# Four layers on one core: three modulations made in the combination of the experts, and five waits moved

### What is the reference?

```python
for L in range(4):
    mod = silu(L_c) @ L_wmod                       # 256 -> 6 * 256
    sa, ca, ga, sb, cb, gb = mod                   # shift, scale, gate for attention and for the ffn
    ga = (2 * (ga >= 0) - 1) * maximum(abs(ga), 0.25)     # gb likewise
    h = layernorm(x) * (1 + ca) + sa
    x = x + ga * attention[L](h)
    h = layernorm(x) * (1 + cb) + sb
    x = x + gb * ffn[L](h)
# ffn[0]: 32 experts, top 2 of 4 groups, top 4 experts, 64 slots per expert, late tokens dropped,
#         plus a shared expert; ffn[1], ffn[2]: silu(gate) * up, then down
```

### What was edited?

The Silu of all four conditioning vectors is made once, at the start. The combination makes the modulations of layers 1, 2 and 3, with the loads of their weights, and the two feed-forward blocks make none. The shared sums are taken ahead of the gathers, the gathers are awaited tile by tile, and the norm follows two tiles behind and not four. In the routing the order of the shared expert's parts changes on TensorE and VectorE. In the experts the last three weight loads wait for the third fetch of rows; a dropped token points at slot 0 and has weight 0, so that the buffer of gathered rows need not be cleared.

```diff
 # start: Silu of all layers at once
-        act.activation(self.core.sc[:], self.core.craw[:, self.layer, :], ACT.Silu).then_inc(self.s["sc"], 1)
+        act.activation(self.core.sc[:], self.core.craw[:], ACT.Silu).then_inc(self.s["sc"], 1)
...
     def products(self, pe):
-        pe.wait_ge(s["sc"], self.layer + 1)
+        pe.wait_ge(s["sc"], 1)
+        if self.layer:
+            pe.wait_ge(s["modc"], 2 * self.layer)
+            pe.wait_ge(s["gate"], 5 * self.layer - 3)
         pe.wait_ge(core.s_wmod, 16 * (self.layer + 1))
...
 # routing, TensorE
-            for n in range(KT * CHUNKS):
+            for n in range(2):
                 gate_up(n)
             pe.wait_ge(chosen_done, 1)
...
             last.then_inc(placed, 1)
+            for n in range(2, KT * CHUNKS):
+                gate_up(n)
+            pe.wait_ge(sigmoid_done, 1)
+            def count(i):
+                pe.wait_ge(which_done, i + 1)
...
+            count(0)
+            count(1)
             pe.wait_ge(hid_done, KT * CHUNKS)
-            pe.wait_ge(sigmoid_done, 1)
             for i in range(TILES):
...
                 last.then_inc(downed, 1)
-                pe.wait_ge(which_done, i + 1)
...
+                if i + 2 < TILES:
+                    count(i + 2)
 # routing, VectorE
-            for n in range(2):
-                hidden(n)
             g3 = gm[:, 0, :, :].rearrange("p t g -> p (t g)").rearrange("p (n a) -> p n a", a=1)
...
-            for n in range(2, KT * CHUNKS):
+            for n in range(2):
                 hidden(n)
             dve.wait_ge(placed, 1)
...
             for i in range(TILES):
+                if i == 3:
+                    for n in range(2, KT * CHUNKS):
+                        hidden(n)
 # experts
         def _(sp):
+            sp.wait_ge(rows_loaded[2], 16)
             for n in range(13, PAIRS):
                 sp.dma_start(wexp[n], A["l0_wexp"][n]).then_inc(loaded[3], 16)
...
-                    after(dve.tensor_scalar(late[:], pos4[:], float(CAP), DROPPED, ALU.is_ge, ALU.mult))
-                    after(dve.tensor_tensor(idx[:], slot[:].rearrange("p t k -> p (t k)"), late[:].rearrange("p t k -> p (t k)"), ALU.add))
+                    after(dve.tensor_scalar(early[:], pos4[:], float(CAP), None, ALU.is_lt))
+                    after(dve.tensor_tensor(idx[:], slot[:].rearrange("p t k -> p (t k)"), early[:].rearrange("p t k -> p (t k)"), ALU.mult))
...
-                if 6 <= q < 14:
-                    pool.wait_ge(downed, 5)
-                    pool.memset(picked[:, 4 * (q - 6):4 * (q - 6) + 4, :], 0.0).then_inc(cleared, 1)
-            pool.wait_ge(cleared, 8)
 # combination
-        mod = Modulation(core, 1, 6, 7)
+        mods = {layer: Modulation(core, layer, 6, 7) for layer in range(1, LAYERS)}
-        LAG = 4
+        LAG = 2
+        @block.sync
+        def _(sp):
+            mods[1].load_next(sp, A)
+            mods[2].load_next(sp, A)
...
         def _(pe):
-            mod.products(pe)
+            mods[1].products(pe)
+            mods[2].products(pe)
             for i in range(TILES):
                 norm.turn(pe, i, banks)
+                if i == 1:
+                    mods[3].products(pe)
...
         def _(dve):
-            mod.spread(dve)
+            mods[1].spread(dve)
             for i in range(TILES):
                 dve.tensor_tensor(shared[:, i, :], shared[:, i, :], core.gates[0][:, 1, :], ALU.mult).then_inc(step, 1)
                 n += 1
-                dve.wait_ge(step, n)
+            for i in range(TILES):
+                dve.wait_ge(step, i + 1)
                 dve.tensor_tensor(core.x[:, i, :], core.x[:, i, :], shared[:, i, :], ALU.add).then_inc(step, 1)
                 n += 1
-                dve.wait_ge(step, n)
-                if i == 1:
-                    mod.keep_cols(dve)
-                    mod.keep_rows(dve)
-                if i % 2 == 0:
-                    dve.wait_ge(gathered[i // 2], 2 * 16 * TOP)
+            dve.wait_ge(step, n)
+            for i in range(TILES):
+                for layer in range(1, LAYERS):
+                    if i == (None, 0, 3, 6)[layer]:
+                        mods[layer].keep_cols(dve)
+                        mods[layer].keep_rows(dve)
+                        if layer + 1 < LAYERS:
+                            mods[layer + 1].spread(dve)
+                dve.wait_ge(gathered[i], 16 * TOP)
 # end of attention 1
-            sp.wait_ge(mixed_done, STEPS)
-            sp.dma_start(core.wmod[:], A["wmod2"]).then_inc(core.s_wmod, 16)
 # the feed-forward blocks of layers 1 and 2
-            mod.load_next(sp, A)
-            mod.products(pe)
-            mod.condition(act)
-            mod.spread(dve)
-            mod.keep_cols(dve)
-            mod.keep_rows(dve)
```

More of the change, by code:

```diff
@@ L64, in __init__ @@
         self.half_neg = sb("half_neg", [P, 1], F32)
-        self.modcs = [sb(f"modc{b}", [P, 4, KT], F32) for b in range(2)]
-        self.gates = [sb(f"gate{b}", [P, 2, D], F32) for b in range(2)]
+        self.modcs = [sb(f"modc{b}", [P, 4, KT], F32) for b in range(LAYERS)]
+        gates = [sb(f"gate{b}", [P, 2, D], F32) for b in range(3)]
+        self.gates = [gates[0], gates[1], gates[0], gates[2]]
         self.use_layer(0)
@@ L81, in __init__ @@
         self.rstd = sb("rstd", [P, TILES], F32)
-        self.sc = sb("sc", [P, KT], F32)
+        self.sc = sb("sc", [P, LAYERS, KT], F32)
         self.scb = sb("scb", [P, KT, P], F32)
@@ L96, in use_layer @@
     def use_layer(self, layer):
-        self.modc = self.modcs[layer % 2]
-        self.gate = self.gates[layer % 2]
+        self.modc = self.modcs[layer]
+        self.gate = self.gates[layer]
     def load_early(self, sp, A, layer):
@@ L175, in keep @@
         core, s = self.core, self.s
-        modc = core.modcs[self.layer % 2]
+        modc = core.modcs[self.layer]
         if i == 0 and self.which == 0:
@@ L205, in products @@
                     last = pe.matmul(cols[:, v, m:m + 1], core.wmod[:, k, part * D + m * P:part * D + m * P + P],
-                                     core.sc[:, k:k + 1], start=(k == 0), stop=(k == KT - 1))
+                                     core.sc[:, self.layer, k:k + 1], start=(k == 0), stop=(k == KT - 1))
         last.then_inc(s["cols"], 1)
@@ L216, in spread @@
         core, s = self.core, self.s
-        dve.wait_ge(s["sc"], self.layer + 1)
+        dve.wait_ge(s["sc"], 1)
+        if self.layer:
+            dve.wait_ge(s["rows"], self.layer)
         for k in range(KT):
-            dve.tensor_copy(core.scb[:, k, :], core.sc[:, k:k + 1].to_broadcast([P, P])).then_inc(s["scb"], 1)
+            dve.tensor_copy(core.scb[:, k, :], core.sc[:, self.layer, k:k + 1].to_broadcast([P, P])).then_inc(s["scb"], 1)
     def keep_cols(self, dve):
         core, s, cols = self.core, self.s, self.cols
-        modc = core.modcs[self.layer % 2]
+        modc = core.modcs[self.layer]
         dve.wait_ge(s["cols"], self.layer + 1)
@@ L231, in keep_rows @@
         before = 5 * self.layer
-        gate = core.gates[self.layer % 2][:].rearrange("p g d -> p (g d)")
+        gate = core.gates[self.layer][:].rearrange("p g d -> p (g d)")
         dve.wait_ge(s["rows"], self.layer + 1)
@@ L1009, in _ @@
             last.then_inc(placed, 1)
+            for n in range(2, KT * CHUNKS):
[3 more added lines that the diff above has]
+                pe.wait_ge(which_done, i + 1)
+                for q in range(EXPERTS // 2):
+                    last = pe.matmul(listed[:, q, :], which[i % 3][:, 2 * q:2 * q + 2, :].rearrange("p a c -> p (a c)"),
+                                     token_of[:, :, i], start=(i == 0 and q == 0), stop=(i == TILES - 1),
+                                     skip_group_check=True)
+                last.then_inc(counted, 1)
+            count(0)
+            count(1)
             pe.wait_ge(hid_done, KT * CHUNKS)
-            pe.wait_ge(sigmoid_done, 1)
             for i in range(TILES):
@@ L1129, in experts @@
         prod = carve(core.arena, (TILES * TOP, EXPERTS))[0].rearrange("p (t k) e -> p t k e", k=TOP)
-        s4, pos4, late, early, slot = [core.sb("pick_" + name, [P, TILES, TOP], F32, ctx)
-                                       for name in ("weight", "place", "late", "early", "slot")]
+        s4, pos4, early, slot = [core.sb("pick_" + name, [P, TILES, TOP], F32, ctx)
+                                       for name in ("weight", "place", "early", "slot")]
         den = core.sb("den", [P, TILES], F32, ctx)
@@ L1144, in experts @@
         stored = [core.sem(f"e_stored{r}", ctx) for r in range(4)]
-        cleared = core.sem("cleared", ctx)
         core.finished += [turned, bt_kept, upped, silued, hid_done, hid_turned, ht_kept, downed]
@@ L1284, in _ @@
                 if n == 8:
-                    after(dve.tensor_scalar(early[:], pos4[:], float(CAP), None, ALU.is_lt))
```

(21 more changed lines are left out.)

### What does the profiler show before the change?

One profiled execution on the slowest core, in us unless ns is written; L12 is line 12 of the kernel. 1 busy time (PEld: TensorE's weight loads), 2 busy tenths in 40 slices (PEclk: granted clock), 3 DMA queues, 4 the chain that ended last, 5 costly groups with the idle time before them and its releaser, 6 DMA issues. The chain is left out here.

```text
span 1535.6 us, 24984 instructions
## 1 busy us (share of the span) xinstructions
PE 1339.1 (87%) x8756; PEld 1114.3 (73%) x8756; DVE 1029.1 (67%) x2252; ACT 775.8 (51%) x1852; POOL 271.8 (18%) x434
## 2 busy tenths in 40 slices
PE   5999999999999769238999999999799899899426
PEld 4899998998998644227998889888676466688115
DVE  4567767767767674457778777877644488543784
ACT  3566656656655414036666666666532355522611
POOL 2211111111110116744212212221101000000000
PEclk8999999999999788659999999999989999899758
DMA  5000000000000363120000000001110200000000
GB/s 203 14 15 15 15 15 15 15 15 15 8 1 23 105 264 113 47 76 25 8 8 19 8 25 8 1 2 63 42 62 1 93 1 1 15 0 0 28 0 28
DMA packets 15643, 54.22 MB, mean 35 GB/s; under 512 B 3046, under 2 KB 5774, under 8 KB 14369
## 3 DMA queue, kind: packets, MB, share of 16 engines
q1 hardware_dynamic: 12448, 46.91, 8.6%
q0 software_dynamic: 3072, 5.72, 1.2%
HBM read 51.10 MB, written 4.19 MB: 36 GB/s over the span
## 5 line engine op out<-in xcount | busy, mean ns | idle before, releaser
L530 PE MATMUL acc<-pt,v 128*128 128x256 f32 (+1 forms) x960 | 140.7, 288 | 1.7 <-DVE att L789 1.7
L500 PE MATMUL acc<-k,q 128*128 128x512 f32 (+3 forms) x576 | 124.6, 343 | 0.0
L647 ACT ACTIVATE pt<-acc 128x512 fp32r<-128x512 f32 (+1 forms) x192 | 87.2, 489 | 72.1 <-PE acc L513 70.1
L530 PEld LDWEIGHTS acc<-pt,v 128*128 128x128 f32 x960 | 121.7, 190 | 2.1 <-DVE att L789 2.1
L181 ACT ACTIVATE ht<-acc,modc 128x128 f32<-128x128 f32 x128 | 48.6, 454 | 139.4 <-PE acc L171 138.8
L1720 ACT ACTIVATE wmod<-acc,nmax 128x128 f32<-128x128 f32 (+5 forms) x96 | 69.3, 722 | 94.6 <-DVE nmax L1899 94.6
L635 ACT ACTIVATE ht<-acc,nmax 128x128 f32<-128x128 f32 (+7 forms) x128 | 95.2, 744 | 38.5 <-DVE nmax L767 35.7
L156 POOL TENSOR_TENSOR rstd<-veps,half_neg 128x1 f32<-128x1 f32 x64 | 36.4, 570 | 432.1 <-DVE veps L150 432.0
L480 PE MATMUL acc<-h_part,qk_part 128*128 128x512 f32 x384 | 102.8, 404 | 4.9 <-DVE h_part L805 4.9
L500 PEld LDWEIGHTS acc<-k,q 128*128 128x128 f32 x576 | 96.2, 189 | 12.7
L777 DVE TENSOR_TENSOR pt<-acc,pt 128x512 fp32r<-128x512 f32 (+1 forms) x192 | 99.6, 547 | 8.2 <-ACT pt L647 8.2
(11 more groups left out here) (406 smaller groups left out, 3262.7 us busy)
## 6 DMA issues: line engine op xcount, KB each, us to landing
wmod<-in_wmod SPq DMA_DIRECT2D x4, 1536.0 KB, 6.9
wexp<-in_l_wexp SPq DMA_DIRECT2D x8, 768.0 KB, 20.1
arena<-in_l_wo SPq DMA_DIRECT2D x2, 2048.0 KB, 11.8
picked<-in_l_wexp SPq DMA_DIRECT2D x5, 768.0 KB, 12.7
early<-in_l_wqk SPq DMA_DIRECT2D x14, 257.0 KB, 2.6
arena<-in_arena SPq DMA_DIRECT2D x1, 3072.0 KB, 12.7
arena<-in_arena SPq DMA_DIRECT2D x1, 2310.0 KB, 8.5
wlast<-in_l_wexp SPq DMA_DIRECT2D x3, 768.0 KB, 6.1
```

The lines of the kernel that those rows point to most:

```text
L500: pe.matmul(S[u % 2][:, c:e], q[b][mq][:, i * P:i * P + P], k[b][mk][:, c:e], start=(mq + mk == 0), stop=(mq == 1 and e < n))
L530: last = pe.matmul(V[:, at:], v[h % 3][mv][:, j, :], pt[d % 2][mp][:, j, at:], start=(j + mv + mp == 0), stop=(mv == 1 and j == 2 * a + 1))
L647: act.activation(pt[d % 2][0][:, 4 * c:4 * c + m, u % 2 * P:u % 2 * P + P], T[at % 2][:, 0:m * P].rearrange("p (t d) -> p t d", t=m), ACT. ...
```

### How fast was the old version?

| what | value |
|---|---|
| median of three runs | 1539.48 us |
| the profiled execution, its span | 1537.3 us, 1535.6 us |
| TensorE busy | 1339.1 us, 87% of the span |
| VectorE, ScalarE, GpSimd busy | 1029.1, 775.8, 271.8 us |
| routing, 524.0 to 570.0 us: TensorE busy, granted clock | 38.97 us, 0.78 |
| experts, 570.0 to 618.9 us: TensorE busy, granted clock | 35.63 us, 0.86 |
| combination, 618.9 to 678.0 us: TensorE, VectorE, GpSimd busy, granted clock | 15.64, 33.76, 38.53 us, 0.53 |
| opening of layer 1's feed-forward, 1113.2 to 1124.9 us: TensorE busy, granted clock | 10.09 us, 0.54 |
| opening of layer 2's feed-forward, 1333.0 to 1344.7 us: the same | 10.04 us, 0.50 |

### What was predicted before the run?

The gain was put at two feed-forward openings, where TensorE makes a modulation before the up-products. Openings 15, routing 1.5 and experts 3, less 2 for the combination, gave 17.5 us, from 1539.5 to 1522 us, range 1514 to 1530 us.

### Faster or slower?

Faster: a run takes 0.64% less time than it did.

The change takes the kernel from 1539.82 to 1529.34 us (medians of four runs each), a ratio of 0.9936 with a 95% interval of 0.9920 to 0.9952. It is faster, by 10.5 us, where 17.5 us were forecast.

What follows compares the result with a forecast made beforehand.

Steps and rivals of the forecast that it cites:

- the feed-forward openings: Two feed-forward blocks: without the modulation ahead, up-products start about 7.2 us earlier in each; counted 2 x 7.5 = 15 us.
- the routing and the experts: Routing: VectorE skips a 2.68 us wait, 1.5 us counted; experts: weights behind the third fetch, 3 us counted.
- the combination: It pays for the modulations: GpSimd waits some 6 us, the end saves some 5 us; counted +2 us.
- its two corrections: Feed-forward openings: losing ScalarE's small Silu may give another microsecond; a slower clock on colder TensorE may take it back.
- a colder TensorE: Feed-forward openings: a slower clock may take back the microsecond gained from the lost Silu; no size of its own.
- one wait and one saving: Combination: GpSimd waits some 6 us for tile 0's variance; gathering by tile and earlier sums save some 5 us.
- The other side: Combination: three modulations one after another hold back gathers and turns, over 20 us longer, some 1543 us; slower 0.03.

### Why was the prediction right in its direction and 7 us too far?

The time is 10.5 us lower, from 1539.82 to 1529.34 us; 17.5 us were forecast. The median lies 0.7 us inside the upper end of the forecast range, 1514 to 1530 us. By blocks, the 7.0 us that are missing are 0.6 us at the feed-forward openings, 1.0 us in the routing and the experts, 3.8 us in the combination, and 1.6 us by which the medians differ less than these blocks together.

**The main cause, as forecast: the feed-forward openings.** In each of the feed-forward blocks of layers 1 and 2 TensorE had 40 products of a modulation ahead of its first up-product. With the modulations made elsewhere the first up-product starts 3.2 us after the opening and not 11.6, and the blocks are 7.17 and 7.22 us shorter. With the 40 products put back at the head of TensorE's queue, and no Silu, gate work or load with them, the two blocks grew by 5.3 and 6.2 us again and the kernel took 1539.93 us, against 1539.12 us of the kernel before in the same runs: that alone takes the gain in the time away. With the changes of routing, experts and combination alone, and the two modulations left in the feed-forward blocks, the kernel took 1538.02 us against 1539.96 us, a ratio of 0.9993 (0.9983 to 1.0003).

**Its size held, and its two corrections met.** The forecast of 7.5 us per block counted 7.2 us for the earlier start, perhaps a microsecond more without ScalarE's small Silu, and a colder TensorE that might take it back. It had no size for the last term; that the two came out nearly equal, 1.2 us each, is luck. The products start 8.4 us earlier, since ScalarE's rounding now opens the block. Most of the 1.2 us more are not the Silu (0.20 us) but the table load that stood before it (1.28 us). On the other side the first 12 up-products take 0.9 to 1.0 us longer, so the blocks are 7.2 us shorter and not 8.4. In layer 2's block the granted clock was 0.52 in the 3.3 us before them, in which TensorE had no product to make, near the lower of the engine's two levels (1.2 and 2.4 GHz), and 0.61 in the first dozen, which took 4.77 us; in layer 1's block it was 0.50 in the first dozen, which took 5.50 us. A later dozen took 2.72 us at 1.00. These are 398, 458 and 227 ns a product. The page "TensorE: Matmul & The Clock Gate" of the Trainium skill, section "Wait — 56ns, not 53.3ns?", puts back-to-back products of 512 columns at 426.7 ns on the slow clock and 215.7 ns on the fast one; the traces are near it, 5 to 7% over, with 458 ns at 0.50 and 227 ns at 1.00, and the dozen at 0.61 lies between.

**The routing and the experts: 4.5 us forecast, 3.5 measured.** In the routing VectorE no longer waits for a half of the shared expert, and its chain lost 2.9 us; but the block ends with the last down-products and their copies, which now come after the last count, and 0.6 us were left of the 1.5 forecast. The experts lost 2.9 us of the 3 forecast: the first rows land sooner, and TensorE waits 4.67 us for them, not 8.77. That this comes from holding the last weight loads behind them fits the rows, but no run changed it alone.

**The step that failed: the combination, +2 us forecast, +5.8 measured.** The step counted one wait and one saving: GpSimd, two tiles ahead, would wait some 6 us for the variance of tile 0, and the end would give some 5 us back. That wait is there (6.15 us), about half of it VectorE's own wait of 3.31 us for TensorE's products of the first modulation. The end does get 4.4 us shorter, from 14.2 to 9.8 us behind the last gather. Its reading was off in one place: tiles 6 and 7 did not both start at 666.48 in the kernel before, as tile 7 was summed from 670.55.

```profile
670.55 2.05 DVE L1369 SCALAR_TENSOR_TENSOR x<-picked,wk,x 128x256 f32<-128x256 f32 x4
```

GpSimd's row of gathers grew by 10.1 us, from 45.2 to 55.3 us; the sum named the 6 us and took what follows at nothing. The 1.5 MB weight load of the third modulation runs beside the gathers of tile 3, which are used 6.1 us after their last issue; GpSimd waits another 2.9 us for that tile. The last 1.1 us go with two more roots inside the row (GpSimd's small operation on the variance of a tile). And dropped tokens now fetch a row each, 2.7 MB more: the last gather is used 3.0 us after its issue and not 1.7, which takes 1.3 us off the saving at the end, and the wait at tile 3 is 0.9 us shorter without these rows. Undone one by one the three delays were worth 3.8 us (VectorE's finishing of the first two modulations, the gate work, one tile later), 2.3 us (no weight loads) and 2.0 us (dropped tokens not fetched) of the combination's 65.1 us; undone together 10.2 us in a single run, and the combination then takes 54.9 us, less than the 59.4 us of before. The page "Trainium Kernel Development and Optimization" of the Trainium skill says in its section "Key Constraints" that transfers issued from the queues of SyncE, ScalarE and GpSimd run on the same 16 DMA engines and interleave. The traces fit that: beside the load, issued by SyncE, a tile came 6.1 us after its last gather, and in the kernel without the loads that wait is gone.

**What the sum took for nothing: the start, the two attentions and layer 3.** The five blocks whose work was moved or reordered sum to -12.1 us in the two traces, and the medians differ by 10.5. In the pair of traces the other four blocks are 5.2 us longer. Some of that is the choice of executions, since the one profiled before was 2.5 us under its median and the one after 1.0 us over. Some seems to come with the change. Layer 3 took 112.1 to 112.3 us in all five traces whose feed-forward blocks have no modulation and 110.8 to 111.6 us in the three others; its first 16 products take 9.52 us after the change and 8.80 us before. The start with the attention of layer 0 took 525.8 to 526.9 us in the six traces with three modulations in the combination and 524.6 and 524.9 us in the other two. Why, stays open.

**The other side.** The forecast named three modulations one after another in the combination as the way to a slower kernel, with over 20 us more. TensorE does make them nearly one after another (products from 616.6, 634.1 and 655.1 us). What holds the gathers back is the gate work, with VectorE's wait for the products ahead of it, and the loads, and the block grew by 5.8 us.

### What carries over to other kernels?

Work that nothing before it holds up is best put where its engine is idle, but "idle" is to be read for every engine and queue that it uses: here TensorE had room in the combination, while VectorE's gate work and the weight loads stood in the way of another engine's gathers. With a short lag between a producer and a consumer that feeds it in turn, every detour of the producer becomes a wait of the consumer; look for a detour's place by the consumer's next wait, not by the producer's free time. (No run here has the three modulations with the old lag of four tiles.) And an operation left out because it is off the path (the clearing of a buffer) can put more bytes on it.

### What did the runs show of the hardware?

A gather of rows issued by GpSimd mostly comes every 1.30 us, whether it fetches the rows of dropped tokens or skips them; it is the landing that differs. Where VectorE waited for a tile and no weight load ran beside it, the tile was used 1.6 to 1.9 us after its last gather was issued with dropped rows skipped, and 1.9 to 3.9 us after it with them fetched from one slot. Whether the added bytes or the single slot that they all read is the reason was not tried.

A stretch of attention of layer 1, 41 to 70 us after its opening, in which all eight kernels do the same work, had a granted clock of 0.94 in three of the eight traces (the change, the change with the gate work one tile later, and the change without the weight loads) and of 1.00 in the other five. The block took 434.3 us in the trace before and 435.7 us with the changes of routing, experts and combination alone, and 435.8 to 437.4 us in the six traces with three modulations in the combination. Two traces against six don't settle whether this comes with the change.
